# One more gathered row of the last head moved from GpSimd's indirect DMA to single direct DMAs, and ScalarE's attention step moved inside its run of diagonals

### What does this kernel compute?

```python
q = (x @ Wq).reshape(b, n, HEADS, DIM) * DIM ** (-0.5)           # 8 heads of 128
kv_scores, indices = _pk(x, Wq_pk, pk_keys)                      # for each node and head: 16 picked rows, softmaxed scores
ind = indices + offsets[None, None, :, None]                     # a head has its own 16384 rows of the table
k = einsum('bnhk,bnhkd->bnhd', kv_scores, keys_table[ind])       # weighted sum of 16 key rows
v = einsum('bnhk,bnhkd->bnhd', kv_scores, values_table[ind])     # and of 16 value rows
attn = softmax(where(causal, einsum('bihd,bjhd->bhij', q, k), -big))
out = einsum('bhij,bjhd->bhid', attn, v)                         # then @ Wo
```

### Which lines change?

`SIDE` goes from 4 to 5: the first 5 picks of head 7 are fetched one by one, and GpSimd starts that head at pick 5. SyncE fetches 368 rows of a tile and ScalarE 272, in 21 turns instead of 17. `side` has two buffers, taken by the tile's parity, with a semaphore each for what has landed, and `side_done` starts at 2, so that the fetches of a tile wait for the tile before the previous one. In ScalarE's stream the attention step (`hop`) of a turn stands in the middle of that turn's diagonals and fetches and no longer behind them.

```diff
-SIDE = 4
-SIDE_GROUPS = ((SIDE, 8), (8, 12), (12, TOPK))
+SIDE = 5
+SIDE_GROUPS = ((SIDE, 9), (9, 13), (13, TOPK))
-SP_FETCHES = [(j, q, q + 32) for j in range(2) for q in range(0, P, 32)] + [(3, 0, 32), (3, 32, 64)]
-ACT_FETCHES = ([(2, q, q + 12) for q in range(0, 120, 12)] + [(2, 120, P)]
-               + [(3, q, q + 12) for q in range(64, 124, 12)] + [(3, 124, P)])
+SP_FETCHES = ([(j, q, q + 32) for j in (0, 1) for q in range(0, P, 32)]
+              + [(4, 0, 32), (4, 32, 64), (4, 64, 96), (4, 96, 112)])
+ACT_FETCHES = ([(j, q, q + 16) for j in (2, 3) for q in (0, 16)]
+               + [(j, q, q + 12) for j in (2, 3) for q in range(32, P, 12)] + [(4, 112, P)])
...
-        side = sb("side", [P, SIDE, 2 * D])
+        side = sb("side", [P, 2, SIDE, 2 * D])
...
-        sp_landed = sem("sp_landed")
-        act_landed = sem("act_landed")
+        sp_landed = sems("sp_landed", 2)
+        act_landed = sems("act_landed", 2)
...
-        T_FETCHES = (0, 1, 2, 4, 5, 6, 7, 8, 9, 10, 11, 12, 15, 16, 17, 18, 19)
+        T_FETCHES = tuple(range(21))
...
                     upto = q1 if j == j1 - 1 else min(q1, q + 2)
                     for q in range(q, upto):
-                        fetch(act, jf, q, picks[q - q0]).then_inc(act_landed, 16)
+                        fetch(act, tf, jf, q, picks[q - q0]).then_inc(act_landed[tf.p], 16)
                     q = upto
+                    if hop and j == (j0 + j1) // 2 - 1:
+                        hop()
...
+                    of, k, part = pair_at(prev, t, turn)
+
+                    def hop():
+                        if of:
+                            if part == 0: copy_kT(of, k)
+                            if part == 1: scores_exp(of, k)
+                            if part == 2: copy_pT(of, k)
+                            if part == 3: copy_oT(of, k)
 
                     if h + 1 < H:
-                        diagonals(t, h + 1, group, (t, T_FETCHES.index(turn)) if turn in T_FETCHES else None)
+                        diagonals(t, h + 1, group, (t, T_FETCHES.index(turn)) if turn in T_FETCHES else None, hop)
                     elif nxt:
-                        diagonals(nxt, 0, group)
-                    of, k, part = pair_at(prev, t, turn)
-                    if of:
-                        if part == 0: copy_kT(of, k)
-                        ...
+                        diagonals(nxt, 0, group, None, hop)
+                    else:
+                        hop()
...
-                    pe.wait_ge(sp_landed, (t.n + 1) * (16 * SP_ROWS))
-                    pe.wait_ge(act_landed, (t.n + 1) * (16 * ACT_ROWS))
+                    pe.wait_ge(sp_landed[t.p], (t.i + 1) * (16 * SP_ROWS))
+                    pe.wait_ge(act_landed[t.p], (t.i + 1) * (16 * ACT_ROWS))
...
-            pe.sem_inc(side_done, 1)
+            pe.sem_inc(side_done, 2)
```

More of the change, by code:

```diff
@@ L355, in addresses, with fetch @@
             return picks
-        def fetch(queue, j, q, at):
-            return queue.dma_start(side[q:q + 1, j, :].bitcast(U8), table_bytes[bass.ds(at, ROW_BYTES)].unsqueeze(0))
+        def fetch(queue, t, j, q, at):
+            return queue.dma_start(side[q:q + 1, t.p, j, :].bitcast(U8), table_bytes[bass.ds(at, ROW_BYTES)].unsqueeze(0))
         @block.sync
@@ L373, in side_rows @@
                     for q in range(q0, q1):
-                        fetch(sp, j, q, picks[q - q0]).then_inc(sp_landed, 16)
+                        fetch(sp, t, j, q, picks[q - q0]).then_inc(sp_landed[t.p], 16)
             def load_after(t):
@@ L781, in copy_xnT, with diagonals @@
                 A.copy(xnT[:, j, :], ps_c[:, 0, :]).then_inc(xnT_ready[j], 1)
-            def diagonals(t, h, group, between=None):
+            def diagonals(t, h, group, between=None, hop=None):
                 j0, j1 = ROW_GROUPS[group]
@@ L890, in step @@
                     h, group = divmod(turn, NG)
+                    of, k, part = pair_at(prev, t, turn)
[5 more added lines that the diff above has]
+                            if part == 3: copy_oT(of, k)
                     if h + 1 < H:
-                        diagonals(t, h + 1, group, (t, T_FETCHES.index(turn)) if turn in T_FETCHES else None)
+                        diagonals(t, h + 1, group, (t, T_FETCHES.index(turn)) if turn in T_FETCHES else None, hop)
                     elif nxt:
-                        diagonals(nxt, 0, group)
-                    of, k, part = pair_at(prev, t, turn)
-                    if of:
-                        if part == 0: copy_kT(of, k)
-                        if part == 1: scores_exp(of, k)
-                        if part == 2: copy_pT(of, k)
-                        if part == 3: copy_oT(of, k)
+                        diagonals(nxt, 0, group, None, hop)
+                    else:
+                        hop()
                     if group == NG - 1:
@@ L1002, in weigh @@
                 if j1 == TOPK and h == SIDE_HEAD:
-                    pe.wait_ge(sp_landed, (t.n + 1) * (16 * SP_ROWS))
-                    pe.wait_ge(act_landed, (t.n + 1) * (16 * ACT_ROWS))
+                    pe.wait_ge(sp_landed[t.p], (t.i + 1) * (16 * SP_ROWS))
+                    pe.wait_ge(act_landed[t.p], (t.i + 1) * (16 * ACT_ROWS))
                     for j in range(SIDE):
-                        ins = mm(acc, diag[:, b, j, :], side[:, j, :], start=False, stop=False)
+                        ins = mm(acc, diag[:, b, j, :], side[:, t.p, j, :], start=False, stop=False)
                     ins.then_inc(side_done, 1)
```

### What does the profiler show before the change?

How to read it: one execution, slowest core, us unless ns; L and a number is a source line. 1 busy time by engine, 2 the same in 40 slices (tenths; PEclk the granted TensorE clock), 3 DMA queues, 4 the chain that set the end, 5 groups by cost and what they waited for, 6 DMA issues and landing times.

```text
span 10038.1 us, 168841 instructions
## 1 busy us (share of the span) xinstructions
PE 6471.1 (64%) x26240; PEld 5267.5 (52%) x26240; DVE 4336.8 (43%) x20554; ACT 4294.8 (43%) x12801; POOL 7529.4 (75%) x7953
## 2 busy tenths in 40 slices
PE   5666666666666666666666666666666666666666
PEld 4555555555555555555555555555555555555554
DVE  4434445344343443444534435344344453443532
ACT  3444444444444444444444444444444444444443
POOL 6777777777777777777777777777777777777776
PEclk7888888888787888788888888888888888888887
DMA  3333333333333333333333333333333333333333
GB/s 100 111 110 111 110 111 110 110 111 110 111 111 110 110 111 110 110 110 111 111 110 110 110 111 111 110 111 111 110 111 110 111 110 110 110 110 111 110 110 91
DMA packets 479787, 1100.99 MB, mean 110 GB/s; under 512 B 171776, under 2 KB 224128, under 8 KB 478464
## 3 DMA queue, kind: packets, MB, share of 16 engines
q0 software_dynamic: 380928, 1040.70, 36.0%
q1 hardware_dynamic: 72960, 34.51, 1.3%
q10 hardware_dynamic: 24576, 12.63, 0.5%
HBM read 1082.99 MB, written 4.19 MB: 108 GB/s over the span
## 4 chain that ended last, share of the span: by engine, by line
POOL 73%; issue 24%; PE 2%; DVE 1%; DMA 1%; POOLq 0%; ACT 0%; DVEq 0%; ACTq 0%
POOL rows L443 73%; PE ps_kv L984 1%; DMA rows<-in_table_dram,row_idx 1%; DVE hid_e L671 0%; POOLq L439 0%; PE ps_c L984 0%; PE ps_sim L984 0%; POOLq L440 0%; PE ps_hid L984 0%; DVE best_u L536 0%; DVE best_u L548 0%; PE ps_at L984 0%; DVE best L544 0%; DVE hid_g L672 0%; DVE pair_left L572 0%
## 5 line engine op out<-in xcount | busy, mean ns | idle before, releaser
L443 POOL DMA_INDIRECT rows<-in_table_dram,row_idx x7936 | 7525.4, 948 | 2464.1 <-issue 2454.0
L984 PE MATMUL ps_kv<-rows,diag 128*128 128x256 f32 x15872 | 4975.3, 475 | 2871.2 <-DMA rows<-in_table_dram,row_idx 2165.5
L984 PEld LDWEIGHTS ps_kv<-rows,diag 128*128 128x128 f32 x15872 | 3708.8, 242 | 3805.2 <-DMA rows<-in_table_dram,row_idx 1762.6
L801 ACT ACTIVATE diag<-ident,row_w 128x128 f32<-128x128 f32 x8192 | 3047.8, 399 | 2193.1 <-issue 2168.4
L475 DVE TENSOR_TENSOR at_sm<-ps_at,causal 128x256 f32<-128x256 f32 x256 | 108.8, 425 | 1713.6 <-PE ps_at L984 1712.3
L466 DVE SCALAR_TENSOR_TENSOR ln_c<-ln_r,ln_ve 128x1 f32<-128x1 f32 x256 | 56.8, 222 | 1250.4 <-ACT ln_r L777 1231.9
L822 ACT ACTIVATE at_p<-at_sm,at_negmax 128x128 f32<-128x128 f32 x512 | 200.3, 392 | 898.7 <-DVE at_negmax L477 898.5
L832 ACT COPY at_oT_sb<-ps_at 128x256 f32<-128x256 f32 x256 | 95.4, 372 | 652.2 <-PE ps_at L984 548.6
L984 PE MATMUL ps_c<-w_sb,hid_g 128*128 128x128 f32 x512 | 153.7, 455 | 336.9 <-DVE hid_g L672 336.9
L593 DVE TENSOR_TENSOR apart<-ps_pair,top_place 128x640 f32<-128x640 f32 (+1 forms) x256 | 355.3, 1388 | 13.8
L596 DVE TENSOR_REDUCE row_f<-apart 128x32 f32<-128x640 f32 (+1 forms) x256 | 355.0, 1387 | 8.8
(11 more groups left out here) (152 smaller groups left out, 6538.5 us busy)
## 6 DMA issues: line engine op xcount, KB each, us to landing
side<-in_table_dram SPq DMA_DIRECT2D x20480, 1.0 KB
side<-in_table_dram ACTq DMA_DIRECT2D x12288, 1.0 KB
rows<-in_table_dram,row_idx POOLq DMA_INDIRECT x7936, 2.8
x_in<-in_x_dram SPq DMA_DIRECT2D x64, 64.0 KB
out_dram<-out_sb SPq DMA_DIRECT2D x64, 64.0 KB
adj_in<-in_adj_dram SPq DMA_DIRECT2D x64, 32.0 KB
wq_pk_sb<-in_wq_pk_dram SPq DMA_DIRECT2D x1, 512.0 KB, 4.2
keys_sb<-in_keysT_dram SPq DMA_DIRECT2D x2, 256.0 KB, 5.3
```

The lines of the kernel that those rows point to most:

```text
L443: pool.indirect_dma_start(out=rows[:, slot, j, :], out_offset=None, in_=table, in_offset=bass.IndirectOffsetOnAxis(ap=row_idx[:, t.p, h, j ...
L801: ins = A.activation(diag[:, h % 2, j, :], ident[:, :], ACT.Copy, scale=row_w[:, t.p, h, j:j + 1])
L984: return T.matmul(out, lhsT, rhs, start=start, stop=stop)
```

### What were the times without the change?

| | |
|---|---|
| time, median of 3 executions | 10042.66 us |
| the profiled execution, its own time / its span | 10040.13 / 10038.1 us |
| granted TensorE clock, mean of the span | 0.814 |
| busy: GpSimd (POOL) | 7529.4 us, 75% |
| busy: TensorE matmul (PE) | 6471.1 us, 64% |
| busy: VectorE (DVE) / ScalarE (ACT) | 4336.8 / 4294.8 us, 43% each |
| chain that ended last | POOL 73%, issue 24%, PE 2% |
| direct row fetches by SyncE / ScalarE | 20480 / 12288 |
| indirect DMAs by GpSimd | 7936 |

### Did it help?

The edit saved 0.69% of the run time.

The kernel after took 9967.29 us (median of 4 executions, 9965.87 to 9990.53) against 10043.24 us of the kernel before (4 executions, 10041.31 to 10046.08): ratio 0.9931, 95% interval 0.9918 to 0.9943. That is 76 us less.

The account below looks back on a forecast made before the run. The prediction took GpSimd's back-to-back indirect DMAs to bound the kernel. Removing 64 at 1.253 us each takes 80.2 us from 10042.7 us, giving 9962.5 us; it predicted 9963 us, range 9957 to 9990.

Parts of the forecast that it names:

- SyncE fits: SyncE's single-row fetches: 368 rows at 0.392 us take 144 us, stores and loads about 2 us, within a 155.4 us tile.
- the forecast's own sum: Whole kernel: 10042.7 us less 80.2 us for 64 of GpSimd's indirect DMAs at 1.253 us gives 9962.5 us.
- The second buffer lets it start some 12 us earlier: SyncE's row fetches: with two `side` buffers they start when addresses are ready, some 12 us earlier, landing well before use.
- ScalarE pays some 20 us a tile, and its waits take them up: ScalarE's stream: 80 more fetches and 4 more turns cost some 20 us per tile, mostly absorbed by its waits.
- the waits that the forecast listed: ScalarE's largest waits for other engines, 2129 us in all, 33 us per tile, claimed to be mostly slack.
- The rival, in which only 14 of the 20 us fit: ScalarE's waits are links of serial chains: tile 161 us, kernel about 10350 us; strongest way to slower (slower: chance 0.08).
- The moved copies shorten steps that are off the path: TensorE's attention steps: copies moved between the diagonals shorten them, but they are off the path; no size given.

### Why was the prediction right, and which of its terms were off?

The prediction was 9963 us (9957 to 9990), by taking 64 indirect DMAs of GpSimd, at 1.253 us each, out of a program that this engine bounds. Measured were 9967.29 us.

**The main cause is the number of GpSimd's indirect DMAs.** GpSimd issues them back to back; at 124 a tile the kernel takes 10043 us, at 123 it takes 9967 us. With the fifth pick gathered again and everything else of the change kept, it took 10044.69 us. With that pick left out altogether and no fetch added, it took 9968.20 us, and with two picks left out 9889.85 us. So one indirect DMA less in each tile gave 76 us in the change, 75 us when a pick was left out, and 79 and 81 us in two variants of the change (one buffer for the single rows; attention step back behind the diagonals); two less gave 150 us. The prediction said 80 us for one.

**GpSimd's time per DMA does not change with the 128 single rows that move to the other queues.** It is 1.2532 and 1.2540 us in two kernels with 512 single rows a tile, 1.2537 and 1.2538 us in two with 640. (In the profiled execution of the kernel after, also with 640, it is 1.2572 us; that execution took 23 us more than the other three, which a change of the single rows does not explain, as they have as many.) No run has none at all. The Trainium skill, in "DMA: Bandwidth & Descriptors", section "Issuing engines are not separate DMA queues", says that DMAs begun by different engines run on the same 16 DMA engines, and that issuing from several saves only the sequencer's time for beginning a DMA, usually a small part of the DMA itself. No run here shows the first half by itself. On the second, the trace agrees that it is issuing time that is saved: the data moved stay the same (1100.99 and 1101.82 MB, 110 GB/s in both). But it is not small here: GpSimd's own 1.25 us for each DMA is the whole effect.

**"SyncE fits": right, with one term too small and the tile too long.** Forecast were 144 us for 368 rows and about 2 us for SyncE's loads and stores, in a tile of 155.4 us, which would leave 9 us. But 155.4 us (124 x 1.253) is the tile of the kernel before; with 123 indirect DMAs and the forecast's own sum it is 154.1 us. The rows took 144.8 us. What lies between two runs of rows is 5.7 us on average, read from the kernel in which SyncE fetched 408 rows and waited for other engines some 100 us in all: 4.1 us in one tile of a pair and 7.2 us in the other, where the loop starts over. So SyncE is occupied for about 150.5 of 154.1 us, and about 4 us are left. Its waits say the same from the other side: 259.3 us after the start, 4.1 us a tile. With 408 rows it needs 165.9 us a tile, and the kernel took 10732.47 us. The room ends close behind the value that the change took.

**"The second buffer lets it start some 12 us earlier": right, and worth nothing in time.** In the kernel before SyncE started 10.4 to 14.3 us after the addresses were ready, in the kernel after 2.2 us. In one tile that was read, the last of SyncE's fetches was issued 13.6 us before TensorE used them with two buffers and 3.7 us with one. But with both parities on one buffer the kernel took 9964.69 us. SyncE, occupied for about 150.5 us, came back to the buffer before it was free, and waited 3.8 us a tile for TensorE; TensorE waited 47.9 us in all for the single rows, and none of it reached GpSimd. One buffer was enough, by those 3.8 us.

**"ScalarE pays some 20 us a tile, and its waits take them up": right.** ScalarE's waits for other engines fell from 3037 to 1709 us, and the time in which it is occupied grew by 20.0 us a tile. That most of the waits that the forecast listed, 33 us a tile, are slack is not shown: those four fell by 15 us a tile, the rest of the 20.7 us came out of its other waits. TensorE's waits for diagonals grew from 647.8 to 1247.4 us, and its waits for gathered rows shrank from 2230.9 to 1729.4 us. GpSimd waited 10.7 us for TensorE, against 10.1 us before. The rival, in which only 14 of the 20 us fit and the kernel takes 10350 us, did not come about.

**"The moved copies shorten steps that are off the path": right as to the path.** With the attention step back behind the diagonals the kernel took 9962.66 us. The steps themselves gain little from the move: TensorE's wait for the normalised weights of the attention is 58.8 us in all with it and 101.5 us without, and TensorE's wait for diagonals is 265 us longer with it.

**The missing 5 us (9967.3 against the sum of 9962.5) are within what equal kernels differ by.** Four kernels that GpSimd bounds, all with 7872 indirect DMAs, have medians of 9962.66, 9964.69, 9967.29 and 9968.20 us, and the one that adds no fetch at all is the highest. The kernel before ranged from 10039.50 to 10046.42 us. The spread goes with GpSimd's pace: in the profiled executions that took 9962.05 (one buffer) and 9969.95 us (one pick left out), busy and idle time by count (without the start) give (7467.4 + 2445.5 - 44.1) / 7872 = 1.2537 and (7475.3 + 2445.8 - 45.0) / 7872 = 1.2546 us. The sum took its pace, 1.2532 us, from one execution, and 0.001 us more or less is 8 us of the time; that it came so close is in part luck. Why the pace varies so from one execution to the next was not found.

### What carries over to other kernels?

Where one engine issues the same instruction back to back over the whole span and waits for nothing, a change is worth the number of instructions that it takes from that engine times their pace, start to start; here that sum was right within 5 us of 10,000 for one instruction a tile, and 10 us off for two (150 us against 160). What an engine that takes over the work can bear is its occupied time, gaps between its runs and the return of the loop included, not the time of the run alone: a tile of 154.1 us left SyncE about 4 us, not 9. The tile to fit into is the one after the change, which is shorter by what the change takes out. And a second buffer or a new order of work next to such a change should be timed by itself, since each of them was worth nothing in time here.

### What did the runs show of the hardware?

- An indirect DMA of 128 rows of 1 KB occupies GpSimd for 0.95 us, with 0.30 us of issue before the next. With the start left out, the pace was 1.2540 us with 512 single rows a tile fetched by the other two engines (four picks, the rest of the change kept) and 1.2538 us with 640 (attention step behind the diagonals).
- One execution of the kernel after, the profiled one, took 9990.53 us, 23 us above the median of the four. All of it lies in GpSimd's pace, 1.2572 us against 1.2538 us in the profiled execution with the attention step moved back (9963.16 us): 0.0034 us x 7872 = 27 us. Its mean indirect DMA was 952 ns, those of the other kernels with as many 949 or 950 ns. It did not come again in the 12 executions of three other kernels that GpSimd bounds with as many indirect DMAs, which took 9962.05 to 9969.95 us, and its cause is open.
- A single row fetched by SyncE with an address from a register costs 0.39 us of its queue, of which 0.228 us is the DMA instruction. In ScalarE's queue, two such fetches stretch the time from the start of one diagonal to that of the next from 0.29 us ((1.55 - 0.40) / 4, five in a row) to 0.64 us.
